# Graph layer with top-4 rows, one core: x W^T moved between block 0's products, maxima joined, stores split otherwise, two gathered rows of the last tile scaled by ScalarE and added by TensorE

### What is the reference?

```python
def laplacian(A):
    dinv = 1 / sqrt(A.sum(-1)); return A * dinv[:, None] * dinv[None, :]
t = sigmoid(theta)
S = laplacian(adj)
S = I + S * t[0] + (S @ S) * t[1]
S = laplacian(S)
S = S * (rank of each entry in its row < 4)      # the four largest entries of a row stay
y = (S @ x) @ W.T + b
out = layernorm(x + y)                           # over the 64 columns, eps 1e-5
```

### Which lines change?

At the start: the second half of adj's first block is loaded by the queue that loads the first half, the tile `first` (pair block 0, identity, theta, masks) by ScalarE's queue behind a first Sigmoid, and x^T and W^T ahead of adj's block 1. ScalarE converts 896 columns of block 0 with their sum where it was 1024, and VectorE sums the other 458. GpSimd makes `t0_diag` in place of half of `b_lo` of block 0, which VectorE now makes whole. VectorE makes the other half of `at_hi` for block 1 too. x W^T stands ahead of the hi*lo products of block 0.

At the end: the maxima of the early chunk are written beside the second chunk, so that one search finds the early four; the winners of the last chunk are the elementwise maximum with the early four turned round. Gathers of the last tile take 80 rows of indices where they took 128. Two of its gathered rows are scaled by ScalarE and added through the identity by TensorE into the sum that the products with y go to; VectorE adds the other two. Three batches of matmuls whose result nobody reads (`fill`) stand between the last products and these. The outputs of the first nine tiles are stored in a transfer of their own; the last tile's store is split at row 38, not 64.

```diff
-    THIRD = 2 * BANK
+    EIGHTH = 7 * 128
+    STORED = 38
+    PICKS = 80
-    WARM = 11
+    WARM = 12
...
             sp.dma_start(a_ring[:, 0, 0:HALF], adj[0:128, 0:HALF]).then_inc(half_in[0], 16)
-            sp.dma_start(keep[:, PICKED - 256:PICKED - 256 + FIRST], first).then_inc(first_in, 16)
+            sp.dma_start(a_ring[:, 0, HALF:N], adj[0:128, HALF:N]).then_inc(half_in[1], 16)
+            sp.dma_start(q[:, 0, 0:XW + C], xw_t).then_inc(xw_in, 16)
             for k in range(1, RING):
                 load_a(k)
                 load_pair(k)
-                if k == 2:
-                    sp.dma_start(q[:, 0, 0:XW + C], xw_t).then_inc(xw_in, 16)
...
+            sp.wait_ge(normed, T - 2)
+            sp.dma_start(out[0:(T - 2) * 128, :].rearrange("(t p) c -> p t c", p=128),
+                         h[:, 0:T - 2, :]).then_inc(stored, 16)
             sp.wait_ge(normed, T - 1)
-            sp.dma_start(out[0:(T - 1) * 128, :].rearrange("(t p) c -> p t c", p=128),
-                         h[:, 0:T - 1, :]).then_inc(stored, 16)
+            sp.dma_start(out[(T - 2) * 128:(T - 1) * 128, :], h[:, T - 2, :]).then_inc(stored, 16)
             sp.wait_ge(normed, T)
-            sp.dma_start(out[(T - 1) * 128:(T - 1) * 128 + EVEN, :], h[0:EVEN, T - 1, :]).then_inc(stored, 16)
-            sp.wait_ge(stored, 48)
+            sp.dma_start(out[(T - 1) * 128:(T - 1) * 128 + STORED, :], h[0:STORED, T - 1, :]).then_inc(stored, 16)
+            sp.wait_ge(stored, 64)
...
-            act.dma_start(a_ring[:, 0, HALF:N], adj[0:128, HALF:N]).then_inc(half_in[1], 16)
             act.wait_ge(cleared, 1)
             nc.scalar.activation(unread_gate[:, :], to_rows[:, 0:2], ACT.Sigmoid)
-            for i, part in enumerate((slice(0, HALF), slice(HALF, THIRD))):
+            act.dma_start(keep[:, PICKED - 256:PICKED - 256 + FIRST], first).then_inc(first_in, 16)
+            for i, part in enumerate((slice(0, HALF), slice(HALF, EIGHTH))):
                 act.wait_ge(half_in[i], 16)
...
-            nc.scalar.activation(b_hi[:, 0, THIRD:N], a_ring[:, 0, THIRD:N], ACT.Copy).then_inc(part_ready, 1)
-            act.wait_ge(gate_ready, 1)
-            nc.scalar.activation(t0_diag[:, :], ident, ACT.Copy, scale=t_gate[:, 0:1]).then_inc(t0_ready, 1)
+            nc.scalar.activation(b_hi[:, 0, EIGHTH:N], a_ring[:, 0, EIGHTH:N], ACT.Copy).then_inc(part_ready, 1)
             for k in range(1, K):
                 high(k)
-                pair_high(k)
+                if k > 1:
+                    pair_high(k)
...
             nc.scalar.activation(final_t, final_t_ps, ACT.Copy).then_inc(final_in, 1)
+            act.wait_ge(plain_ready, 1)
+            for j in range(2):
+                act.wait_ge(last_picked[j], 16)
+                nc.scalar.activation(parts_up[:, j * C:j * C + C], picked[0:LAST, (T - 1) % GS, j, :], ACT.Copy,
+                                     scale=plain[0:LAST, j:j + 1]).then_inc(parts_scaled, 1)
...
             for m in range(2):
                 product(m, 0, at_lo, b_hi)
-            pe.wait_ge(first_lo, 1)
+            y_products()
             pe.wait_ge(lo_full, 1)
             product(0, 0, at_hi, b_lo).then_inc(steps_done, 1)
...
-                if k == 2:
-                    y_products()
...
+            def fill(count):
+                for n in range(count):
+                    nc.tensor.matmul(ps[:, 2 * SET:2 * SET + BANK], at_hi[:, 0, 0, :], b_hi[:, 0, 0:BANK],
+                                     start=True, stop=True)
+            fill(3)
             pe.wait_ge(evacuated, T - 1)
             pe.wait_ge(scaled, T + 2)
             turn_final(final, final_t_ps)
-            pe.wait_ge(compared, 3)
+            fill(4)
+            pe.wait_ge(compared, 2)
             turn_final(rest, rest_t_ps)
+            fill(2)
+            for j in range(2):
+                pe.wait_ge(parts_scaled, j + 1)
+                nc.tensor.matmul(final_ps, ident[0:LAST, 0:LAST], parts_up[:, j * C:j * C + C],
+                                 start=(j == 0), stop=False)
             pe.wait_ge(weight_in, 1)
...
             dve.wait_ge(gate_ready, 1)
-            nc.vector.tensor_scalar(at_hi[:, 1, 0, :], first_pair[:, 1, :], rinv_k[:, 0:1], t_gate[:, 1:2],
-                                    ALU.mult, ALU.mult).then_inc(first_hi, 1)
+            other_high(0, first_pair)
...
-            nc.vector.tensor_tensor(b_lo[:, 0, HALF:N], a_ring[:, 0, HALF:N], b_hi[:, 0, HALF:N].bitcast(f32),
-                                    ALU.subtract).then_inc(lo_full, 1)
+            low(0)
...
-                nc.vector.max(part_top[0:p, 8 * n:8 * n + 8], s).then_inc(parts, 1)
+                if n == 1:
+                    dve.wait_ge(parts, 1)
+                    nc.vector.max(top[0:p, m, :], q[0:p, m % QS, c - 8:c + cw]).then_inc(maxed, 1)
+                else:
+                    nc.vector.max(q[0:p, m % QS, CUT - 8:CUT] if n == 0 else late_top[0:p, :], s).then_inc(parts, 1)
...
-                nc.vector.max(top[0:p, m, :], part_top[0:p, 0:16]).then_inc(maxed, 1)
...
-                nc.vector.tensor_tensor(beats[0:p, :], late, early_up[0:p, :], ALU.is_ge).then_inc(compared, 1)
+                nc.vector.tensor_tensor(winners[0:p, 0:TOP], late, early_up[0:p, :], ALU.max).then_inc(compared, 1)
                 dve.wait_ge(compared, 1)
-                nc.vector.tensor_tensor(winners[0:p, 0:TOP], late, beats[0:p, :], ALU.mult).then_inc(compared, 1)
-                dve.wait_ge(compared, 2)
                 nc.vector.match_replace(rest, winners[0:p, :], final, 0.0).then_inc(compared, 1)
                 nc.vector.tensor_tensor(beats[0:p, :], late, early_up[0:p, :], ALU.is_lt).then_inc(compared, 1)
-                dve.wait_ge(compared, 4)
-                nc.vector.scalar_tensor_tensor(coef[0:p, m, :], beats[0:p, :], e[0:p, m:m + 1], early_up[0:p, :],
-                                               ALU.mult, ALU.mult).then_inc(coef_ready, 1)
+                dve.wait_ge(compared, 3)
+                nc.vector.tensor_tensor(plain[0:p, :], beats[0:p, 0:2], early_up[0:p, 0:2], ALU.mult
+                                        ).then_inc(plain_ready, 1)
+                nc.vector.scalar_tensor_tensor(coef[0:p, m, 2:TOP], beats[0:p, 2:TOP], e[0:p, m:m + 1],
+                                               early_up[0:p, 2:TOP], ALU.mult, ALU.mult).then_inc(coef_ready, 1)
...
-                for j in range(TOP):
+                for j in range(first, TOP):          # first = 2 in the last tile, else 0
...
-                    if m == T - 1 and j == TOP - 1:
-                        dve.wait_ge(final_done, 1)
-                        nc.vector.scalar_tensor_tensor(h[0:p, m, :], final_ps, e[0:p, m:m + 1], h[0:p, m, :],
-                                                       ALU.mult, ALU.add).then_inc(mixed, 1)
...
+                if m == T - 1:
+                    dve.wait_ge(final_done, 1)
+                    nc.vector.scalar_tensor_tensor(h[0:p, m, :], final_ps, e[0:p, m:m + 1], h[0:p, m, :],
+                                                   ALU.mult, ALU.add).then_inc(mixed, 1)
...
+                p = 128 if m < T - 1 else PICKS
...
-                    pool.indirect_dma_start(picked[:, m % GS, j, :], None, y_dram if m < T - 1 else y_right_dram,
-                                            bass.IndirectOffsetOnAxis(top_at[:, m, a:a + 1], 0)
+                    pool.indirect_dma_start(picked[0:p, m % GS, j, :], None, y_dram if m < T - 1 else y_right_dram,
+                                            bass.IndirectOffsetOnAxis(top_at[0:p, m, a:a + 1], 0)
...
-            pool.wait_ge(part_ready, 1)
-            pool.tensor_tensor(b_lo[:, 0, 0:HALF], a_ring[:, 0, 0:HALF], b_hi[:, 0, 0:HALF].bitcast(f32), ALU.subtract
-                               ).then_inc(first_lo, 1)
+            pool.wait_ge(gate_ready, 1)
+            pool.tensor_scalar(t0_diag[:, :], ident, t_gate[:, 0:1], None, ALU.mult).then_inc(t0_ready, 1)
```

More of the change, by code:

```diff
@@ L99, in program @@
         rstd = sb("rstd", [128, T])
-        part_top = sb("part_top", [128, 8 * len(LAST_CHUNKS)])
+        late_top = sb("late_top", [128, 8])
         early_up = sb("early_up", [128, TOP])
@@ L103, in program @@
         winners = sb("winners", [128, 8])
+        plain = sb("plain", [128, 2])
         at_raw = at_flat[:, :].rearrange("p (b k i) -> p b k i", b=2, k=K)
@@ L129, in program @@
         y_keep = a_ring[:, 2, 0:FINAL * C]
+        parts_up = a_ring[0:LAST, 0, BANK:BANK + 2 * C]
         weight_t = a_ring[:, 3, 0:FINAL * LAST]
@@ L150, in program @@
             sem("part_ready"), sem("part_summed"), sem("first_sum"), sem("hi_full"))
-        first_hi, first_lo = sem("first_hi"), sem("first_lo")
+        first_hi = sem("first_hi")
         rinv_ready, scale_ready = sem("rinv_ready"), sem("scale_ready")
@@ L173, in program @@
             sem("kept_in"), sem("final_done"))
+        plain_ready, parts_scaled = sem("plain_ready"), sem("parts_scaled")
```

(79 more changed lines are left out.)

4 lines of the change are left out of this document (1 added, 3 removed).

### What does the profiler show before the change?

How to read it: one execution, slowest core, us unless ns; L and a number is a source line. 1 busy time by engine, 2 the same in 40 slices (tenths; PEclk the granted TensorE clock), 3 DMA queues, 4 the chain that set the end, 5 groups by cost and what they waited for, 6 DMA issues and landing times.

```text
span 235.5 us, 3078 instructions
## 1 busy us (share of the span) xinstructions
PE 225.5 (96%) x1101; PEld 187.4 (80%) x1101; DVE 164.2 (70%) x293; ACT 78.9 (34%) x166; POOL 147.7 (63%) x152
## 2 busy tenths in 40 slices
PE   7799999999999999999999999999999999999961
PEld 2688888888888888888888888888888888866741
DVE  1899976629994397951960898799599439088574
ACT  4666765207306902020590090081072040020010
POOL 0229999953971998900187788887788786604160
PEclk9999999999999999999999999999999999999995
DMA  6999999658994389407405104104100100000031
GB/s 216 388 366 379 337 255 402 209 195 300 334 287 182 118 264 388 174 1 196 206 1 156 22 0 150 22 6 145 28 6 6 28 11 0 17 6 14 11 73 11
DMA packets 13627, 34.79 MB, mean 148 GB/s; under 512 B 3977, under 2 KB 7222, under 8 KB 13616
## 3 DMA queue, kind: packets, MB, share of 16 engines
q1 hardware_dynamic: 11644, 31.89, 39.2%
q0 software_dynamic: 1808, 2.42, 5.3%
q10 hardware_dynamic: 164, 0.35, 0.4%
HBM read 33.70 MB, written 0.96 MB: 147 GB/s over the span
## 4 chain that ended last, share of the span: by engine, by line
POOL 31%; issue 14%; ACT 3%; DMA 1%; DVE 1%; POOLq 1%; ACTq 0%
POOL keep L843 18%; POOL at_lo L830 4%; POOL at_lo L833 3%; ACT at_hi L343 2%; POOL at_raw L782 2%; DMA keep<-y_right_dram,top_at 1%; POOL at_raw L816 1%; POOL at_hi L783 1%; POOL at_hi L785 1%; ACT at_raw L334 1%; POOL at_raw L820 1%; POOLq L58 0%; POOL at_raw L824 0%; DVE h L754 0%; ACT std L362 0%
## 5 line engine op out<-in xcount | busy, mean ns | idle before, releaser
L457 PE MATMUL ps<-b_hi,at_hi 128*128 128x512 f32 (+3 forms) x324 | 84.7, 368 | 0.0
L457 PE MATMUL ps<-b_lo,at_hi 128*128 128x512 f32 (+4 forms) x270 | 73.5, 368 | 0.0
L457 PE MATMUL ps<-b_hi,at_lo 128*128 128x512 f32 (+4 forms) x270 | 73.4, 368 | 0.0
L457 PEld LDWEIGHTS ps<-b_hi,at_hi 128*128 128x128 f32 (+1 forms) x324 | 56.1, 184 | 10.7
L843 POOL DMA_INDIRECT keep<-y_dram,top_at x40 | 43.0, 1075 | 22.1 <-issue 11.1
L457 PEld LDWEIGHTS ps<-b_lo,at_hi 128*128 128x128 f32 (+1 forms) x270 | 46.7, 184 | 8.9
L457 PEld LDWEIGHTS ps<-b_hi,at_lo 128*128 128x128 f32 (+1 forms) x270 | 46.8, 184 | 8.7
L623 DVE SCALAR_TENSOR_TENSOR keep<-a_ring,row_vec 128x1354 bf16<-128x1354 f32 (+1 forms) x22 | 39.2, 1782 | 16.2 <-DMA row_vec<-vec_dram 12.6
L334 ACT ACTIVATE at_raw<-at_raw,b_scale 128x128 f32<-128x128 f32 x87 | 26.3, 390 | 29.4 <-DMA at_raw<-in_adj_t 29.4
L739 DVE SCALAR_TENSOR_TENSOR h<-keep,coef,h 128x64 f32<-128x64 f32 (+1 forms) x44 | 16.0, 363 | 26.2 <-DMA keep<-y_dram,top_at 24.8
L343 ACT ACTIVATE at_hi<-at_raw 128x768 fp32r<-128x768 f32 x8 | 6.8, 846 | 56.5 <-POOL at_raw L820 43.3
(11 more groups left out here) (120 smaller groups left out, 208.3 us busy)
## 6 DMA issues: line engine op xcount, KB each, us to landing
a_ring<-in_adj SPq DMA_DIRECT2D x26, 677.0 KB, 6.2
at_raw<-in_adj_t SPq DMA_DIRECT2D x8, 768.0 KB, 5.0
row_vec<-vec_dram SPq DMA_DIRECT2D x3, 677.0 KB, 3.9
at_raw<-in_pairs SPq DMA_DIRECT2D x11, 128.0 KB, 6.4
a_ring<-in_adj_tail SPq DMA_DIRECT2D x2, 677.0 KB, 8.7
at_raw<-in_adj_t SPq DMA_DIRECT2D x12, 64.0 KB, 6.0
a_ring<-in_adj SPq DMA_DIRECT2D x2, 338.5 KB, 3.8
keep<-y_dram,top_at POOLq DMA_INDIRECT x40, 2.5
```

The lines of the kernel that those rows point to most:

```text
L457: mm = nc.tensor.matmul(ps[0:w, base + c:base + c + cw], left[:, b, k, 0:w], right[:, k, c:c + cw], start=(k == 0 and n == 0), stop=(k == ...
```

### How fast was the old version?

| | us |
|---|---|
| median of 3 runs | 237.18 |
| profiled execution, its own time | 237.28 |
| profiled execution, span of the trace | 235.5 |
| PE busy (share of the span) | 225.5 (96%) |
| DVE busy | 164.2 (70%) |
| POOL busy | 147.7 (63%) |
| ACT busy | 78.9 (34%) |
| granted TensorE clock, mean | 0.989 |

### What was predicted before the run?

TensorE bounds the middle, left alone; the change acts on the two ends, where TensorE waits. 237.18 - 0.3 (start) - 0.6 (end) gives 236.3 us, range 235.3 to 237.3; within 1% 0.89.

### Did it help?

The edit saved 1.0% of the run time.

| | before | after |
|---|---|---|
| median, us | 238.56 (6 runs, 236.91 to 238.78) | 235.49 (6 runs, 234.96 to 235.93) |
| profiled execution, its time and span, us | 237.28, 235.5 | 235.93, 234.1 |
| PE busy, us (share of the span) | 225.5 (96%) | 227.4 (97%) |
| granted TensorE clock, mean | 0.989 | 0.997 |

The ratio is 0.9898, 95% interval 0.9866 to 0.9929. Four of those six runs of before took 238.4 to 238.8 us; in three later sets of 23, 24 and 13 runs its median was 237.04, 237.08 and 237.12 us, so against its usual time the change is worth about 1.6 us (235.49 / 237.08 = 0.993).

A forecast was written before the change was run, and what follows sets the result against it.

The forecast's parts named there:

- 0.3 us gained at the start: Scaling ahead of the first product: half of its 0.80 us, 0.4 us, gained, less 0.1 us waiting for the diagonal half.
- 0.6 us at the end: Chain behind the last product: 0.2 us from joining the maxima plus 0.4 to 0.8 us over four gathers, counted as 0.6.
- The gathered rows: At the end: VectorE's sum waits for the fourth gathered row, which would come near 230.5 us.
- The joined maxima: Ahead of the last tile's gathers: joining takes 0.17 us and its gap, 0.2 us in all, which goes out.
- each cheaper issue: Last tile's gathers: 80 indices instead of 128 issue 0.1 to 0.2 us faster each, 0.4 to 0.8 us over four.
- The early store: At the end, the early store of outputs: counted as nothing.
- The products with y: At the end: ending at 230.97 us before, now behind two more matmuls, they take over as what ends last.
- the split: Last tile's store, split at another row: counted as nothing.
- The other side: Theta's tile, issued at about 2.6 us, delays the first product 1.5 us; extra matmuls eat the end's gain: 238.7 us; slower 0.05.

### Why was the prediction right or wrong?

The prediction put the kernel at 236.3 us, range 235.3 to 237.3, from 0.3 us gained at the start and 0.6 us at the end; it took 235.49 us. The direction and the places were right; the end's gain was twice what was counted, and several of the steps to it were wrong. That the time still lay in the range, 0.2 us above its lower bound, is partly luck: the range's width took in terms that the sum had left out.

The main cause is the shorter chain behind the last products. From the scaling of the last chunk to the end of the span it took 8.73 us before and 7.46 us after, 1.27 us of the 1.6 us by which 235.49 us lies below 237.1 us, the median of before in larger sets of runs (237.04 of 23, 237.08 of 24, 237.12 of 13). The rest, 0.3 to 0.4 us, is the start. The run times fit this: with the new start alone the kernel took 236.64 us, and the new end took off a further 1.15 us.

The 1.27 us can be followed in the profiles. The last sum, in which VectorE adds the products with y to the output, started 4.59 us behind the scaling before and 3.84 us after. Of these 0.75 us, 0.29 us were the wait for the fourth gathered row: with the early store alone, and again with the lighter gathers alone, the last sum started 4.30 us behind the scaling. The other 0.46 us were there only with TensorE's clock kept up: in the changed kernel without the unread matmuls, in the profile, it was 4.31 us again. Behind the last sum, 0.32 us came from one addition fewer and 0.20 us from the last store.

- **The gathered rows.** The prediction saw rightly that VectorE's last sum waited for the fourth gathered row, and that the products with y would end last once it came sooner. Its 0.6 us for the end doesn't follow from its own rows: the last sum started at 231.36 us and the products ended at 230.97, so that wait could give 0.4 us at most. The joined maxima gave the 0.2 us that were counted: the first gather was issued 2.70 us ahead of the last chunk's scaling instead of 2.49. From each cheaper issue 0.1 to 0.2 us were expected, and this step failed. The issue fell from 0.95 to 0.90 us only; what fell was the landing, from 2.7 to 4.0 us behind the issue to 2.3 to 2.4 us. With 80 indices alone on the kernel of before, the gathers landed in 2.3, 2.3, 3.3 and 2.3 us and the end was 0.3 us shorter.
- **The early store, "counted as nothing".** Beside the lighter gathers it gave nothing that shows: in the changed kernel with the ten full tiles in one store again, the end was 7.46 us as with the early store. What the prediction missed is that the store was part of the wait it set out to shorten. Before, 320 KB of output were issued at 226.56 us, beside the last two gathers, which landed 4.0 and 3.3 us behind their issue. With nine tiles stored early as the only change they landed in 3.0 and 2.7 us, and the kernel took 236.73 us against 237.04 (ratio 0.9976, interval 0.9957 to 0.9995). This takes away the same wait as the lighter gathers do, so the two don't add up; only with the 320 KB written twice did the changed kernel's end rise to 8.25 us. A gather of 80 indices that met the store landed 3.3 us behind its issue, one that met none 2.3 us. The Trainium skill's "DMA: Bandwidth & Descriptors", section "Queues, rings and completion order", says that each DMA engine takes turns between the queues that have work for it, a packet at a time; the later landings fit that, but no run here shows the turns themselves.
- **The products with y.** The prediction let them end where they had ended, with two more matmuls ahead, and gave the three batches of unread matmuls no term for the end's gain. By the profiles this was the largest miss. Without those batches the changed kernel's end took 7.93 us, 0.47 us more: TensorE had idled for 0.80 and 0.96 us between the last small steps, its granted clock was then 0.53 of full speed from 229 to 231 us, mostly the lower of its two levels (1.2 of 2.4 GHz), and the products took 0.97 us; with the batches the clock stayed at 1.00 and they took 0.56 us. That is one profile: the eight runs without the batches have a median of 235.60 us against 235.49, so the 0.47 us isn't shown in the run times. And the old end, which has no such batches, met the full clock in three of six profiles (products of 0.61 us) and the lower one in the other three (0.91 to 1.02 us). The Trainium skill's "TensorE: Matmul & The Clock Gate", section "Part 1: The HAM clock gate", says that the half clock is the default and that activity lifts it; the two traces with and without the batches agree.
- **The smaller terms of the end.** One comparison fewer let the replacement start 1.51 us behind the scaling of the last chunk (228.15 - 226.64) instead of 1.74 (228.51 - 226.77). One addition, the last sum, follows the products instead of two: the statistics start 0.31 us behind the last sum's start, where it was 0.63. The output's last store ends the span 2.0 us after its issue at 232.12 us, 2.2 us before (233.32). That store is split at row 38 instead of 64, and no run changed the split alone; but in all five profiles with the new split the last store took 1.95 to 2.05 us to the span's end, in all six with the old one 2.1 to 2.2. The comparison and the addition were no terms of the prediction, and the split was counted as nothing. How much the two rows moved to ScalarE and TensorE give by themselves no run shows.
- **The start.** 0.3 us was forecast and 0.44 us measured with the start changed alone (236.64 against 237.08 us, ratio 0.9979, interval 0.9949 to 1.0009, so the size isn't sure). Half of the mechanism was right: without GpSimd's long subtraction beside it the scaling took 0.44 us instead of 0.80, and 0.34 to 0.35 us in four other profiles of the new start. What the prediction left out is that the row sum ahead of the scaling is also ready sooner: with the start changed alone its last step began at 5.39 us instead of 6.03, and the first product at 6.18 us instead of 7.28. It also did not foresee how much this varies: the first product began between 6.17 and 7.21 us in six profiles of the new start, by when the tile with theta landed and in one of them the second half of adj's first block.
- **The other side.** The feared late landing of that tile, by an issue at 2.6 us, did not come as told: the issue stood behind a Sigmoid in ScalarE's order, but went out at 1.33 us, ahead of the Sigmoid's execution at 2.03. It landed late all the same in two of six profiles of the new start. In the profile after, ScalarE waited 0.99 us for it, and the first product began at 6.99 us where it began at 6.18 us with the tile in time; that is 0.8 us of the start's gain, not a loss of 1.5 us.

The ratio of 0.9898 holds more than all this, since four of the six runs of before in it took about 1.5 us longer than usual. One such run was caught in a trace: TensorE idled for 2.19 us between warm-up and first product, its granted clock fell to 0.50 in the products that followed, and twelve of them took 1.5 us longer. Of 88 runs with the old start 18 took over 238 us, of 51 with the new start 4. The new start idles less (1.63 us at most in its six profiles), which may be why; but none of those four was traced, so what they waited for stays open. Two theories formed on the way, that the store or the gathers behind it made these runs long, fell with that trace.

### What carries over to other kernels?

When the last wait of a kernel is for a small transfer, look at which larger ones are in flight beside it: both fewer rows in it and an earlier store removed the same 0.3 us here, and doing both bought it once. The small matmuls behind the pauses of an ending chain ran at the full clock in some profiles here and at half in others; with unread matmuls in the pauses the end was 0.47 us shorter in the profile here, though the run times don't show it, and in a traced run of before a longer gap between warm-up and first product was followed by a half clock that cost 1.5 us. Where the median of a kernel lies in one of two groups of runs, profile it until one of each is caught, before forming a theory on where they differ: here the place was the start of the kernel, where the theories had looked at its end.

### What did the runs show of the hardware that was not expected?

- With no large store beside it, an indirect gather with 80 indices instead of 128 is issued only 0.04 us faster (0.90 against 0.94 us), but lands 0.4 us sooner behind its issue (2.3 against 2.7 us).
- A transfer written behind an activation in ScalarE's order was issued at 1.33 us while the activation ran at 2.03 us, behind its table's load (0.73 to 2.01 us).
- The granted clock fell to half after 2.19 us of idle TensorE in one run and stayed full after 1.68 us in another.
- At the old end, the same three pauses of TensorE (0.80, 1.15 to 1.20 and 0.55 us) left the products behind them at the full clock in three profiles (0.61 us) and at the lower one, in whole or in part, in three (0.91 to 1.02 us).
